# Where VectorE splits the transform matrices in the rows stage, and the last group's candidate and z gates by pairs of batches

### Which function is being tuned?

```python
h = relu(bn1(conv1d(xT, conv1_w)))                       # 1 tap
x_conv = relu(bn2(conv1d(h, conv2_w, pad=8)) + xT).T      # 17 taps
s = x @ w_se.T + b_se
A = exp(-distances(s))
x_nmp = A @ relu(x @ w_msg.T + b_msg)
x_in = concatenate([x_conv, x_nmp], -1)
gi, gh = x_in @ w_ih.T + b_ih, x @ w_hh.T + b_hh          # r, z, n parts of 256 each
r = sigmoid(gi_r + gh_r); z = sigmoid(gi_z + gh_z)
n = tanh(gi_n + r * gh_n)
x1 = layernorm(x + (1 - z) * n + z * x)
out = layernorm(x1 + adj @ (x1 @ weight) + bias)
```

### What was edited?

In the rows stage VectorE made, right after the split of conv1's weights, the splits of the tap transform matrix and of the row transform matrix (four instructions), and only then the low parts of pair 0's rows and of pair 1's taps. Now it makes the low parts of pair 0's rows and of pair 1's first two tap groups first, then the two splits (row matrix first), then the other three groups. ScalarE's high parts of pair 1's rows and VectorE's low parts of them wait for the tap matrix's split, since they lie over its raw form.

In the last group, the candidate gate of k = 1 is made in two halves too: TensorE's order was candidate (512 columns), z half 0, z half 1, then three of the four lots of turned rows, eight supports of k = 0, the last lot. It is now candidate half 0, z half 0, candidate half 1, turned rows of k = 0, eight supports of k = 0, turned rows of k = 1 half 0, z half 1; the last lot of turned rows comes between the supports of k = 1 of the two halves. ScalarE's and VectorE's work on k = 1 is cut in halves likewise; the results of group 2 that ScalarE makes (`results_beside`) stand ahead of each z tanh, and the statistics of batches 0 and 1 stand ahead of VectorE's last blend.

```diff
@@ -346,7 +346,8 @@
                 act.wait_ge(s_c, b + 1)
+                if q == 1:
+                    act.wait_ge(s_w, TAPS_SPLIT)
                 if q >= 2:
...
@@ -413,13 +414,6 @@
         assert chain[1] == CONV1_SPLIT
-        dve.wait_ge(s_tdft, 16)
-        chain = rounded_parts(dve, chain, tdft_parts[0][:], tdft_parts[1][:], tdft[:])
-        assert chain[1] == TAPS_SPLIT
-        dve.wait_ge(s_dft, 16)
-        chain = rounded_parts(dve, chain, dft[0][:], dft[1][:], dft_raw[:])
-        assert chain[1] == SETUP
         def taps_in_high(q, n):
...
@@ -439,10 +433,17 @@
         h_low(0)
-        taps_low(groups(1)[:-1])
+        taps_low(groups(1)[:OFIRST])
+        dve.wait_ge(s_dft, 16)
+        chain = rounded_parts(dve, chain, dft[0][:], dft[1][:], dft_raw[:])
+        assert chain[1] == SETUP
+        chain = rounded_parts(dve, chain, tdft_parts[0][:], tdft_parts[1][:], tdft[:])
+        assert chain[1] == TAPS_SPLIT
+        taps_low(groups(1)[OFIRST:OFIRST + 1])
         taps_in_high(2, 0)
-        taps_low(groups(1)[-1:])
+        taps_low(groups(1)[OFIRST + 1:])
         taps_in_high(2, 1)
+        dve.wait_ge(s_w, TAPS_SPLIT)
         h_low(1)
...
@@ -1085,6 +1090,12 @@
+                def last_candidate(part):
+                    cut, _ = z_parts(g, 1)[part]
+                    act.wait_ge(S["n_in"], KT * (g + 1) + part)
+                    act.activation(n[:, 1, cut], r[:, 1, cut], ACT.Tanh, bias=bg[:, 2, 1:2]).then_inc(S["n_done"], 1)
                 def u_high(m, k, *parts):
...
@@ -1202,27 +1213,27 @@
                     support_high(range(2, GB))
-                    results_beside(g - 2, range(2, GB))
                 if last and not behind:
                     hidden_half(1)
-                    if not ahead:
-                        last_adj_high()
+                if ahead:
                     candidate(1)
-                if ahead:
                     conv_high(g + 1)
                     neighbours_high(g + 1)
-                if now:
                     u_high(g, 0)
-                if ahead:
                     z_tanh(1)
                 elif now:
+                    last_adj_high()
+                    u_high(g, 0)
+                    last_candidate(0)
+                    results_beside(g - 1, range(0, 2))
                     z_tanh(1, 0)
-                    results_beside(g - 1, range(0, 2))
                     u_high(g, 1, 0)
+                    last_candidate(1)
+                    results_beside(g - 1, range(2, GB))
                     z_tanh(1, 1)
...
@@ -1417,17 +1428,44 @@
                     dve.tensor_tensor(n[:, k, :], x[i][:, k, :], n[:, k, :], ALU.add).then_inc(S["nx"], 1)
-                    for part, (cut, _) in enumerate(z_parts(g, k)):
-                        if part == 1:
-                            u_low(g, 0)
-                        done = KT * g + k + 1 + part
-                        dve.wait_ge(S["z_tanh"], done)
-                        dve.wait_ge(S["diff"], KT * g + k + 1)
-                        dve.scalar_tensor_tensor(u[:, k, cut], z[:, k, cut], 1.0, u[:, k, cut], ALU.add, ALU.mult).then_inc(S["zdiff"], 1)
-                        dve.wait_ge(S["zdiff"], done)
-                        dve.wait_ge(S["nx"], KT * g + k + 1)
-                        dve.scalar_tensor_tensor(u[:, k, cut], u[:, k, cut], 0.5, n[:, k, cut], ALU.mult, ALU.add).then_inc(S["u_done"], 1)
+                    done = KT * g + k + 1
+                    dve.wait_ge(S["z_tanh"], done)
+                    dve.wait_ge(S["diff"], done)
+                    dve.scalar_tensor_tensor(u[:, k, :], z[:, k, :], 1.0, u[:, k, :], ALU.add, ALU.mult).then_inc(S["zdiff"], 1)
+                    dve.wait_ge(S["zdiff"], done)
+                    dve.wait_ge(S["nx"], done)
+                    dve.scalar_tensor_tensor(u[:, k, :], u[:, k, :], 0.5, n[:, k, :], ALU.mult, ALU.add).then_inc(S["u_done"], 1)
+                def last_reset():
+                    dve.wait_ge(S["r_tanh"], KT * (g + 1))
+                    dve.wait_ge(S["hn_half"], KT * (g + 1))
+                    dve.scalar_tensor_tensor(r[:, 1, :], r[:, 1, :], 1.0, hn[:], ALU.add, ALU.mult).then_inc(S["rn"], 1)
+                def last_sum(part):
+                    cut, _ = z_parts(g, 1)[part]
+                    dve.wait_ge(S["rn"], KT * (g + 1))
+                    dve.wait_ge(S["pe_in"], KT * (g + 1) + part)
+                    dve.tensor_tensor(r[:, 1, cut], last_in_bank(part), r[:, 1, cut], ALU.add).then_inc(S["n_in"], 1)
+                def last_differences(part):
+                    cut, _ = z_parts(g, 1)[part]
+                    dve.wait_ge(S["n_done"], KT * (g + 1) + part)
+                    dve.tensor_tensor(u[:, 1, cut], x[i][:, 1, cut], n[:, 1, cut], ALU.subtract).then_inc(S["diff"], 1)
+                    dve.tensor_tensor(n[:, 1, cut], x[i][:, 1, cut], n[:, 1, cut], ALU.add).then_inc(S["nx"], 1)
+                def last_blend(part):
+                    cut, _ = z_parts(g, 1)[part]
+                    done = KT * (g + 1) + part
+                    dve.wait_ge(S["z_tanh"], done)
+                    dve.wait_ge(S["diff"], done)
+                    dve.scalar_tensor_tensor(u[:, 1, cut], z[:, 1, cut], 1.0, u[:, 1, cut], ALU.add, ALU.mult).then_inc(S["zdiff"], 1)
+                    dve.wait_ge(S["zdiff"], done)
+                    dve.wait_ge(S["nx"], done)
+                    dve.scalar_tensor_tensor(u[:, 1, cut], u[:, 1, cut], 0.5, n[:, 1, cut], ALU.mult, ALU.add).then_inc(S["u_done"], 1)
...
@@ -1567,20 +1604,29 @@
                     graph_moments(g - 1)
-                if now:
+                if ahead:
                     reset_and_sum(1)
                 if now and not ahead:
+                    last_reset()
+                    last_sum(0)
                     dve.wait_ge(S["yrstd"], g)
                     neighbours_low(g + 1)
-                if now:
-                    if g < GROUPS - 1:
-                        u_low(g, 0)
-                    if ahead:
-                        conv_low(g + 1)
+                if ahead:
+                    u_low(g, 0)
+                    conv_low(g + 1)
                     blend(1)
+                elif now:
+                    last_differences(0)
+                    last_blend(0)
+                    last_sum(1)
+                    u_low(g, 0)
+                    last_differences(1)
+                    dve.wait_ge(S["pe_uT"], GROUPS)
+                    norm_stats(0, lambda b: row_banks(False)[0][:, b * D:(b + 1) * D], "stats", "moments", g, range(0, 2))
+                    last_blend(1)
...
@@ -1796,14 +1842,60 @@
                     terms = [] if begun else x_terms(i, KT + k) + neighbour_terms(i, KT + k)
-                    for cut, sums in z_parts(g, k):
-                        cut_terms = [(w, [p[:, cut] for p in r_]) for w, r_ in terms + conv_terms(i, KT + k)]
-                        products(sums, cut_terms, first=not begun).then_inc(S["pe_z"], 1)
-                def turn_rows(k, b):
+                    products(bank_z(g, k)[:], terms + conv_terms(i, KT + k), first=not begun).then_inc(S["pe_z"], 1)
+                def turn_rows(k, b, banks):
                     at = (b % 2) * D + k * P
-                    return nc.tensor.transpose(row_banks(now)[b // 2][:, at:at + P], u[:, k, b * P:(b + 1) * P], ident[:])
+                    return nc.tensor.transpose(banks[b // 2][:, at:at + P], u[:, k, b * P:(b + 1) * P], ident[:])
+                def last_in(part):
+                    cut, _ = z_parts(g, 1)[part]
+                    terms = [(w, [p[:, cut] for p in r_]) for w, r_ in neighbour_terms(i, 2 * KT + 1) + conv_terms(i, 2 * KT + 1)]
+                    if part == 0:
+                        pe.wait_ge(S["z_tanh"], KT * g + 1)
+                    else:
+                        pe.wait_ge(S["e"], GROUPS)
+                    products(last_in_bank(part), terms).then_inc(S["pe_in"], 1)
+                def last_z(part):
+                    cut, sums = z_parts(g, 1)[part]
+                    terms = [(w, [p[:, cut] for p in r_]) for w, r_ in x_terms(i, KT + 1) + neighbour_terms(i, KT + 1) + conv_terms(i, KT + 1)]
+                    if part == 0:
+                        pe.wait_ge(S["hn_half"], KT * (g + 1))
+                    products(sums, terms).then_inc(S["pe_z"], 1)
+                def last_turn(k, part):
+                    pe.wait_ge(S["u_done"], KT * (GROUPS - 1) + k + 1 + k * part)
+                    for b in result_parts(GROUPS - 1)[part]:
+                        mm = turn_rows(k, b, row_banks(False))
+                    return mm
+                def last_support(b, k, parts):
+                    for l, w in parts:
+                        mm = nc.tensor.matmul(support_of(GROUPS - 1, b), up[l][:, k, b * P:(b + 1) * P], w_1[w][:, k, :],
+                                              start=(l, w, k, b % 2) == (0, 0, 0, 0), stop=(l, k, b % 2) == (1, KT - 1, 1))
+                    return mm
```

(50 more changed lines are left out.)

### What does the profiler show before the change?

The page is one execution under the profiler, slowest core; times in us unless marked ns, Lnnn a source line. Parts: engine busy times, 40 slices in busy tenths (PEclk is TensorE's granted clock), DMA queues, the critical chain, the costliest instruction groups (busy, mean ns, idle before and its releaser), DMA issues.

```text
span 271.1 us, 4239 instructions; the slowest of 8 cores (268.8 to 271.1 us)
## 1 busy us (share of the span) xinstructions
PE 260.8 (96%) x1512; PEld 227.7 (84%) x1512; DVE 200.9 (74%) x438; ACT 150.1 (55%) x269; POOL 85.3 (31%) x94
## 2 busy tenths in 40 slices
PE   8979999999999999989999999999999999999992
PEld 7869999998888788867888888888888888888981
DVE  2888777755358675954965888787989959999884
ACT  1567888874447645536747434647253754233693
POOL 3046666604667453010000054100094100290410
PEclk9999999999999999999999999999999999999997
DMA  5784555004887353365410051120410300004013
GB/s 139 217 192 126 148 148 147 2 0 126 244 248 233 112 154 121 101 172 156 118 39 0 0 155 33 50 76 2 107 47 2 105 11 1 2 1 116 2 39 116
DMA packets 18713, 25.84 MB, mean 95 GB/s; under 512 B 2052, under 2 KB 11908, under 8 KB 18692
## 3 DMA queue, kind: packets, MB, share of 16 engines
q1 hardware_dynamic: 17984, 25.36, 33.1%
q10 hardware_dynamic: 708, 0.20, 0.3%
HBM read 19.27 MB, written 6.29 MB: 94 GB/s over the span
## 4 chain that ended last, share of the span: by engine, by line
PE 81%; DMA 8%; DVE 5%; ACT 2%; issue 1%; SPq 1%; ACTq 0%
PE gl_gate L1593 33%; PE gl_work L1593 14%; PE gl_gate L1615 8%; PE gl_work L496 5%; PE gl_work L510 4%; PE gl_work L1615 3%; PE gl_gate L496 3%; DMA x<-xT 3%; PE gl_gate L476 2%; DMA gl_spectra_in<-products_f 2%; DMA tr_taps<-taps 2%; PE gl_work L1689 1%; PE gl_work L476 1%; PE gl_work L1702 1%; PE gl_work L1806 1%
## 5 line engine op out<-in xcount | busy, mean ns | idle before, releaser
L934 POOL TENSOR_TENSOR gl_rstd<-gl_moments,gl_eps 128x4 f32<-128x4 f32 x3 | 1.7, 555 | 82.8 <-DVE gl_moments L1439 82.8
L765 POOL TENSOR_TENSOR hf_low<-spectra,hf_high 128x512 fp32r<-128x512 f32 x14 | 19.3, 1382 | 24.0 <-ACT hf_high L955 23.9
L321 POOL TENSOR_TENSOR tr_taps_low<-tr_taps,tr_taps_high 128x512 fp32r<-128x512 f32 (+1 forms) x11 | 17.1, 1550 | 11.6 <-DVE tr_taps_high L431 11.6
L1593 PE MATMUL gl_gate<-x_high,w_hh_high 128*128 128x512 f32 (+1 forms) x46 | 17.9, 389 | 0.0
L384 DVE TENSOR_TENSOR taps_spectrum_low<-gl_work,taps_spectrum_high 128x448 fp32r<-128x448 f32 x24 | 14.8, 622 | 4.0 <-ACT taps_spectrum_high L343 3.7
L1593 PE MATMUL gl_gate<-gl_nmp_high,w_ih_high 128*128 128x512 f32 (+1 forms) x46 | 17.8, 386 | 0.0
L955 ACT ACTIVATE hf_high<-spectra 128x512 fp32r<-128x512 f32 x14 | 8.8, 630 | 16.0 <-PE gl_gate L1615 15.8
L1593 PE MATMUL gl_gate<-x_low,w_hh_high 128*128 128x512 f32 (+1 forms) x46 | 17.6, 382 | 0.0
L1593 PE MATMUL gl_gate<-x_high,w_hh_low 128*128 128x512 f32 (+1 forms) x46 | 17.5, 381 | 0.0
L343 ACT ACTIVATE taps_spectrum_high<-gl_work 128x448 fp32r<-128x448 f32 x24 | 14.1, 586 | 6.2 <-PE gl_work L496 5.3
L1593 PE MATMUL gl_gate<-gl_nmp_high,w_ih_low 128*128 128x512 f32 (+1 forms) x46 | 17.5, 380 | 0.0
(11 more groups left out here) (346 smaller groups left out, 887.3 us busy)
## 6 DMA issues: line engine op xcount, KB each, us to landing
products_f<-yf_out SPq DMA_DIRECT2D x16, 256.0 KB, 3.5
gl_spectra_in<-products_f SPq DMA_DIRECT2D x6, 512.0 KB, 4.2
tr_taps<-taps SPq DMA_DIRECT2D x7, 384.0 KB, 5.3
tr_taps<-taps SPq DMA_DIRECT2D x8, 256.0 KB, 3.9
tr_x<-xT SPq DMA_DIRECT2D x8, 256.0 KB, 4.9
x<-xT SPq DMA_DIRECT2D x4, 512.0 KB, 5.7
w_ih_raw<-w_ihT SPq DMA_DIRECT2D x4, 384.0 KB, 5.2
adj<-adjT SPq DMA_DIRECT2D x4, 256.0 KB, 5.1
```

Of the source, the lines that this page charges most:

```text
L321: pool.tensor_tensor(taps_low_in[q % 2][:, cut], taps_in[q % 2][:, cut], taps_high_in[:, cut].bitcast(F32), ALU.subtract).then_inc(s_il, 1)
L765: engine.tensor_tensor(hf[f % 2][1], spectra[:, :, 2 * f:2 * f + 2, :], hf[f % 2][0].bitcast(F32), ALU.subtract).then_inc(done, 1)
L1593: mm = nc.tensor.matmul(out_, l, r_, start=first and j == 0, stop=last and j == len(calls) - 1)
```

### What were the times without the change?

| what | value |
|---|---|
| time, median of 3 (lowest, highest) | 272.88 us (272.43, 273.03) |
| the profiled execution: time; span of its slowest core | 272.94 us; 271.1 us |
| spans of the eight cores | 268.8 to 271.1 us |
| granted TensorE clock of the cores | 0.994 to 0.999 |
| TensorE busy | 260.8 us, 96% |
| VectorE busy | 200.9 us, 74% |
| ScalarE busy | 150.1 us, 55% |
| GpSimd busy | 85.3 us, 31% |
| the chain that ended last | 81% TensorE, 8% DMA, 5% VectorE, 2% ScalarE |

### Did it help?

Run time stayed within half a per cent, up by 0.45%.

The changed kernel took 274.14 us (median of 9) against 272.93 us for the kernel before (median of 9); the ratio is 1.0045, 95% interval 1.0028 to 1.0063, so 1.2 us slower (0.8 to 1.7). The forecast was 273.5 us, slower, between 271.4 and 274.6 us.

What follows compares the result with a forecast made beforehand. TensorE was taken to bound both places: 272.9 us, less 1.2 us gained in the rows stage, plus near 1.8 us lost in the last group (1.2 + 0.4 + 0.15), gave 273.5 us, between 271.4 and 274.6 us.

Steps and rivals of the forecast that it cites:

- That the two parts work against each other: Whole kernel: TensorE bounds both places; rows stage gains 1.2 us, last group loses near 1.8 us.
- Rows stage, 1.2 us gained (0.9 to 1.7): Rows stage: TensorE's 1.75 us wait for pair 1's low part goes; 1.2 us likeliest gain, carried to the end.
- its limit: Rows stage: not all 1.75 us is kept; pair 2's taps need VectorE's cast, limited by splits and load.
- No TensorE time saved in the last group: Last group: nothing is removed from TensorE; 1.65 us of turned rows and supports move ahead of z half 1.
- a chain behind z half 1 that keeps its length: Last group: tanh, 1.28 us table load, high part, square root, supports' high parts can't move with z half 1.
- The loss there, 1.8 us: Last group: 1.2 us later chain, 0.4 us TensorE wait and 0.15 us smaller pieces, near 1.8 us lost.
- Turned rows and supports ahead of z half 1: Last group, TensorE: six turned rows and eight supports, 1.65 us, move ahead of z half 1.
- TensorE's wait for half 0: Last group: half 0's blend ends near 257.2 us, and TensorE waits some 0.4 us for it.
- Smaller matmuls: Last group: pieces of 256 columns instead of 512 add 0.15 us.
- The slack: Last group: supports' high parts waited only 0.44 us for TensorE, so the chain ends about 1.2 us later.
- The place of ScalarE's results: Last group: ScalarE's z half 0 stands behind results needing a shift that ended only at 254.64 us.
- The rival, that later z half 1 costs only its slack (271.6 us): Last group: statistics and results have left the chain, rows-stage gain stands nearly alone; 271.6 us; chance of faster 0.27.

### Why was the prediction right in direction and too small in size?

The main cause of the slowdown is the order in the last group. TensorE's matmuls for z half 1 were moved behind turned rows and supports, while the chain that ends the kernel starts with that half's tanh; counted from the last hidden product, that tanh starts 2.55 us later (11.17 us against 8.62) and the kernel ends 2.3 us later. The last group's part of the change alone took 275.24 us against 272.96 us (ratio 1.0088), and with z half 1 put back ahead of the turned rows and VectorE's statistics put back behind the last blend it took 274.04 us (1.0049). With ScalarE's tanh of z half 0 put back ahead of the results as well, the ratio was 1.0027 (on another chip), so these two places are some 1.7 of the 2.4 us. The rows-stage part alone made the kernel faster, 271.83 us (0.9955). The sum of both, -1.2 and +2.4 us, is the measured +1.2 us.

**That the two parts work against each other: right.** Each part run alone moved the time in the direction forecast.

**Rows stage, 1.2 us gained (0.9 to 1.7): right, and so was its limit.** The wait of 1.75 us for a low part went, since ScalarE's high part had been ready and only VectorE's matrix splits stood between. With the rows-stage part alone TensorE started pair 1's conv1 1.65 us earlier, but the first matmul on pair 2's taps only 0.85 us earlier, behind a new wait of 0.64 us in the mean. That matmul needs VectorE's cast of those taps and then GpSimd's low part (1.83 us in the changed kernel). The cast used to follow other work without a gap on seven of eight cores; in the changed kernel it waited for the load on five, 0.39 to 1.88 us. There VectorE's earlier work had been hiding the landing time of a load. On the other three VectorE itself was late: one instruction of the tap matrix's split took 1.36 to 1.52 us beside a subtraction of GpSimd, instead of 0.27 or 0.39 us.

The prediction didn't see how much of the old wait was such a lengthening. Before, the low part of the row matrix took 1.38 to 1.47 us on all eight cores, beside GpSimd; with the change it takes 0.42 to 0.43 us. By an estimate from these rows, 1.0 of the 1.75 us of waiting was that one instruction. Before (core 0), then the changed kernel (core 1), then the changed kernel on core 4, where the tap matrix's split is hit:

```profile
14.22 1.27 POOL L327 TENSOR_TENSOR tr_x_low<-tr_x,tr_x_high 128x512 fp32r<-128x512 f32 x1 [9.26 <-ACT tr_x_high L338]
14.31 1.47 DVE L76 TENSOR_TENSOR tr_row_dft_low<-tr_row_dft_raw,tr_row_dft_high 128x256 fp32r<-128x256 f32 x1
...
16.61 0.43 DVE L76 TENSOR_TENSOR tr_row_dft_low<-tr_row_dft_raw,tr_row_dft_high 128x256 fp32r<-128x256 f32 x1
...
16.77 1.36 DVE L76 TENSOR_TENSOR tr_tap_dft_low<-tr_tap_dft,tr_tap_dft_high 128x224 fp32r<-128x224 f32 x1
```

**No TensorE time saved in the last group, and a chain behind z half 1 that keeps its length: right, to 0.2 us.** From half 1's tanh to the end of the span it was 13.3 to 13.6 us with the change and 13.5 to 13.8 us before, over the cores. The table load took 1.28 us both times. The Trainium skill, in "ScalarE: Activation LUTs", section "What ACT_TABLE_LOAD costs", states about 1283 ns for the load, and the trace agrees. It adds about 1380 ns of drain. Here the next instruction starts at 259.70 us, 0.01 us after the load's end at 258.41 + 1.28 us, and the load starts 0.02 us after the tanh, so this trace shows no drain and the measurement decides.

**The loss there, 1.8 us: too small; measured 2.3 us in the trace, 2.4 us by the ratio.** Term by term:

- Turned rows and supports ahead of z half 1: taken as 1.65 us, measured 1.75 us (253.17 to 255.48 us less the wait in it).
- TensorE's wait for half 0: taken as 0.4 us, measured 0.56 us. The prediction put it at the blend's end; it came already at the tanh, since the turned rows of k = 0 go into the bank that the tanh reads.
- Smaller matmuls: taken as 0.15 us; the candidate's 24 matmuls take 2.87 us where its 12 took 2.72 us, so 0.15 us.
- The slack: this was the step that failed most. The supports' high parts had waited 0.44 us for TensorE, and I took all of it off. Half 1's tanh is 2.55 us late and the first supports' high parts 2.21 us late, so 0.34 us were absorbed there; but those of batches 2 and 3 are 2.34 us late and the end 2.33 us, so some 0.2 us of slack is all that reached the end. A wait shown at one instruction is slack for that instruction, not for the chains beside it. The first supports' high parts also need the reciprocal of the square root, and before the change it had ended at 260.36 us, only 0.19 us before they began.

The rows behind this, before (core 0) and then with the change (core 1):

```profile
259.81 0.30 ACT L1147 ACTIVATE gl_rstd<-gl_moments,gl_eps 128x2 f32<-128x2 f32 x1
260.23 0.13 DVE L1470 RECIPROCAL gl_rstd<-gl_rstd 128x2 f32<-128x2 f32 x1
260.40 0.16 DVE L1534 SCALAR_TENSOR_TENSOR gl_shift<-gl_moments,gl_rstd 128x2 f32<-128x2 f32 x1
...
260.12 0.28 ACT L1158 ACTIVATE gl_rstd<-gl_moments,gl_eps 128x2 f32<-128x2 f32 x1
260.43 0.17 DVE L1508 RECIPROCAL gl_rstd<-gl_rstd 128x2 f32<-128x2 f32 x1
260.63 0.40 DVE L1571 SCALAR_TENSOR_TENSOR gl_shift<-gl_moments,gl_rstd 128x2 f32<-128x2 f32 x1
...
260.29 0.73 POOL L935 TENSOR_TENSOR gl_u_low<-gl_u,gl_u_high 128x256 fp32r<-128x256 f32 x1 [3.78 <-ACT gl_u_high L1107]
```

The shift took 0.40 us instead of 0.16 us and ended with GpSimd's subtraction; the statistics of batch 3 stand behind it. That this is why batches 2 and 3 kept less of the slack is read from the trace, and no run tested it.

**The place of ScalarE's results: right.** With half 0's tanh moved ahead of them, it came 1.7 us earlier, TensorE's 0.56 us wait went and half 1's tanh came 0.8 us earlier; the time fell from ratio 1.0088 to 1.0058. The results waited for a shift of four elements that took 1.25 us (251.32 to 252.57 us) exactly while GpSimd's subtraction of 512 columns ran (251.26 to 252.55 us).

**The rival, that later z half 1 costs only its slack (271.6 us): fell.** It took the statistics that had left the chain for the chain's bound. They had left it, but that gave only 0.18 us: from half 1's tanh to the square root it was 2.38 us before (257.43 to 259.81 us) and 2.20 us with the change (257.92 to 260.12 us). The rest of that stretch is the tanh, the table load and the high part on ScalarE, which stand ahead of the square root either way.

What stays open: with z half 1 ahead of the turned rows and half 0's tanh ahead of the results, the last group's part is still 0.7 us slower than before (ratio 1.0027). The trace puts 0.44 us on a later tanh of half 1 (9.06 us against 8.62 us from the last hidden product), with the smaller matmuls and ScalarE's results ahead of it, and 0.41 us on the stretch behind it (3.53 us against 3.12 us to the first supports' high parts), where the last turned rows stand behind the k = 1 supports. No run separated these.

### What carries over to other kernels?

Where one engine is busy without a gap up to the tail, reordering it can't save its time; ask which of its products starts the longest chain on the other engines and do that one first. Moving independent work ahead of it costs that work's full duration (here 1.75 us), and the slack to set against it is the smallest over all chains that end there. When a wait is removed near the start of a kernel, look for the load that the wait was hiding: here 0.64 of the 1.75 us won came back as a wait 5 us later. When a small instruction takes longer than its like, look at what another engine does beside it: here that was, by estimate, 1.0 us of the wait that the change removed. On an in-order engine, side work that waits (results waiting for a shift) must not stand ahead of an instruction that others wait for.

### What did the runs show of the hardware?

A VectorE instruction of 128 x 4 elements took 1.25 us in the changed kernel, 0.85 us before, while GpSimd ran a subtraction between SBUF tiles; it ended 0.02 us after GpSimd's. A like one of 128 x 2 elements in the same trace, with no GpSimd work beside it, took 0.16 us:

```profile
266.36 0.16 DVE L1514 SCALAR_TENSOR_TENSOR gl_shift<-gl_moments,gl_rstd 128x2 f32<-128x2 f32 x1
```

The Trainium skill, in "SBUF — State Buffer", section "SBUF: two separate sides", states that a VectorE instruction with two SBUF inputs and a GpSimd instruction that reads SBUF take their shared port pair as an exclusive lock, whichever starts first, for the whole instruction. The trace agrees: the small instruction started 0.06 us after GpSimd's and lasted to its end, while VectorE's subtractions with one input in PSUM kept their times beside GpSimd (0.62 us for 448 columns at 20.93 us, with GpSimd busy from 20.56 to 22.39 us). The splits of the matrices in the rows stage, the low part of the row matrix before (1.47 us beside GpSimd, 0.43 us alone) and that of the tap matrix on some cores after (1.36 us, 0.39 us alone), show the same.
